# Read-backs, an index broadcast, flag reads and a low half moved in the last layer of a two-layer graph kernel

## The chip, the cores and the metric

The kernel runs on one NeuronCore of a Trainium2 chip. The metric is the device time of one execution in microseconds, as the median of several runs. The times of before are 1668.08, 1670.75 and 1672.67 us.

The engines are named as the profile names them: PE (TensorE matmuls) and PEld (its weight loads), DVE (VectorE), ACT (ScalarE), POOL (GpSimd), SP (SyncE). An engine name with a q (SPq, ACTq, POOLq) stands for its instruction queue where it issues a DMA.

## The reference

```python
# x: 4096 x 512, adj: 4096 x 4096 (sparse, weights 0.05 to 5.42, with a diagonal)
# layer 0: dense attention whose scores have the adjacency added twice
h = relu(layernorm(x))
q, k, v = h @ Wq + bq, h @ Wk + bk, h @ Wv + bv
x = x + softmax(q @ k.T / sqrt(512) + adj + adj) @ v
# layer 1: graph attention, 8 heads of 64, masked by (1 - adj) * -1e10
h = relu(layernorm(x))
wh = (h @ weight).reshape(n, 8, 64)
awh_i, awh_j = (wh * linear_i).sum(2), (wh * linear_j).sum(2)
e = leaky_relu(awh_i[:, None] + awh_j[None], 0.2) + ((1 - adj) * -1e10)[:, :, None]
out = einsum('ijh,jhf->ihf', softmax(e, axis=1), wh)
x = x + out.reshape(n, 512)
```

In layer 1 the mask is so large that a row's softmax picks the single neighbour whose adjacency value is largest, provided the gap to the second largest is large enough. The kernel computes a flag that says whether some row may break this. If it is clear, layer 1 is a gather: row i of the output is x1(i) + wh(argmax_j adj(i, j)). If it is set, a general branch does the full attention. With these inputs the gather branch runs.

## The kernel before

The 4096 rows are 32 tiles of 128 (NT = 32). A step of the main loop does three things at once: the scores of tile tq (bank = Q K^T in 8 blocks of 512 columns, PE at L1083, then DVE adds the adjacency), the product of tile ta with V ("AV(ta)": 8 products of 12 matmuls), and layer 1's projection of tile tl (`layer1`, 12 matmuls, wh = h1 @ weight). P is split in two f16 halves: ACT writes exp (L623) and the high half (L657), DVE the low half (L867), and SP transposes both by DMA (L350) into `work`. Split and transposed blocks rotate through 4 slots, so a high half waits for the transpose four blocks earlier (`pt_in`), and a transpose waits for the product four blocks earlier (`av_done`).

There is no scheduler: each engine runs its own instruction list in the order written, with semaphores between the lists. What the change touches is the end, after the last scores, where only AV(31) and layer 1 of tiles 30 and 31 are left:

- SP, `last_product`: the 8 transposes of AV(31), then the read of the argmax indices as one broadcast into `idx_row` (L414, the upper rows buffer) and 7 read-backs (`load_x1`, L372) that bring x1, the result of layer 0, from `out` into `ht`, where the keys have been until the last scores. The first 8 pairs of tiles were read back in the step before, pairs 8 to 14 are these seven. Each is 512 KB. Then the store of x1(31) (L365), the wait that all x1 stores have landed, the flag.
- ACT: the 8 high halves of AV(31), a copy of x1(30) that is kept (L670), the high half of the turned h1(30) (`turn_high`, L635), the eviction of wh(30) (L643) and its store (L675), then the same for tile 31 (L635, then L641 and L643), the flag.
- POOL: `first_gathers` issues the indirect gathers of wh rows for tiles 0 to 7 (L551) once wh(30) is in DRAM (`wh_out`); then `rsqrt` of tile 31 (L505, L507), then the gathers of tiles 8 to 31, one after the other.
- DVE, last step: x1(31) (L925), its statistics (L928, L931), `seed(0)` to `seed(2)`, the normalised x1(31) (L963), `seed(3)` to `seed(5)`, the low half of the turned h1(31) (L974), `make_one_hot` (L873), then `late` low (L1009), the flag. A seed (L901) adds gathered wh and x1 of a tile into one of 6 banks.
- PE: AV(31), in it the turn of h1(30) (L1157) after the product 1 and layer1(30) after product 2; five `open_bank` (L1166), the turn of h1(31), layer1(31), the flag, then for each tile two matmuls with the one-hot matrix (L1286) that put in the rows of wh(31), which weren't in DRAM when the gathers ran. ACT copies each bank out (L705), SP stores pairs of tiles (L474) and the last two singly (L478).

The flag is read by each of PE, ACT, DVE and SP with `general(eng)` (L221 to L224): a wait on `flag_ok`, a load of one value from SBUF into a register, then a comparison that `If` branches on.

Of the kernel before, what the change touches and what calls it, by code (L numbers as in the profile page):

```python
# [5 lines left out]
N, D, P = 4096, 512, 128  # L6
# [53 lines left out]
def build(nc, x, adj, wq, bq, wk, bk, wv, bv, w1, lin_i, lin_j, out):  # L60
# [10 lines left out]
    with ExitStack() as ctx:  # L71
# [149 lines left out]
        def general(eng):  # L221

            eng.wait_ge(flag_ok, 1)
            return eng.value_load(flag[0:1, 0:1], min_val=0, max_val=1) > 0  # L224

        LOOPS = NT // 2 - 1

# [15 lines left out]
        def main_phase(eng, step, counts=(), per=(), before=None, between=None):  # L243


            step(Tile(0, 0), None, None)
            step(Tile(0, 1), Tile(0, 0), None)
            step(Tile(0, 2), Tile(0, 1), Tile(0, 0))
            step(Tile(0, 3), Tile(0, 2), Tile(0, 1))
            with eng.Fori(1, LOOPS) as k:  # L250
                for c, n in zip(counts, per):
                    c.enter(k - 1, n)
                step(Tile(k, 2), Tile(k, 1), Tile(k, 0))
                step(Tile(k, 3), Tile(k, 2), Tile(k, 1))
            for c, n in zip(counts, per):
                c.leave(LOOPS - 1)
            if before:
                before()
            step(None, Tile(0, NT - 1), Tile(0, NT - 2))
            if between:  # L260
                between()
            step(None, None, Tile(0, NT - 1))


        @block.sync
        def _(sp):
# [104 lines left out]
            def load_x1(n):  # L371
                sp.dma_start(x1_all[:, 2 * n:2 * n + 2],  # L372
                             out_rows[2 * n:2 * n + 2].rearrange("t p n -> p t n")).then_inc(x1_in[n // 2], 16)

            def step(tq, ta, tl, load_adj=True, load_tt=True, load_back=False):
                for g in range(NB):
                    if load_back and g >= LAST_LAG:

                        sp.wait_ge(qk_done, NB * tq.t + g)
                        for n in range(2 * (g - LAST_LAG), 2 * (g - LAST_LAG) + 2):  # L380
                            load_x1(n)
# [20 lines left out]
            def last_product(ta, tl):  # L402
# [8 lines left out]
                sp.wait_ge(qk_done, NB * NT)  # L411
                sp.wait_ge(p_lo, NB * (NT - 1))
                sp.wait_ge(idx16_out, 16)
                sp.dma_start(idx_row, idx_dram.rearrange("t p -> (t p)").partition_broadcast(P)).then_inc(idx_row_in, 16)  # L414
                sp.wait_ge(x1_out, 16 * (NT - 2))
                for n in range(2 * LAST_LAG, NT // 2 - 1):
                    load_x1(n)
# [14 lines left out]
            last_product(Tile(0, NT - 1), Tile(0, NT - 2))  # L432
            last_layer1(Tile(0, NT - 1))
            sp.wait_ge(x1_out, 16 * NT)
            with sp.If(general(sp)):
# [131 lines left out]
        def _(act):  # L567
# [76 lines left out]

            def step(tq, ta, tl):
# [3 lines left out]
                for g in range(NB):  # L649
                    if ta is not None:  # L650
# [3 lines left out]
                        if not (isinstance(ta.t, int) and ta.t == 0 and g < SLOTS):  # L654
# [4 lines left out]
                            .then_inc(p_hi, 1)  # L659
                    if tl is not None and not turned(tl):  # L660
                        if g == 2:
                            h1_high(tl)
                        if g == 5:
                            wh_evict(tl)
# [12 lines left out]
            main_phase(act, step)  # L677

            with act.If(general(act)):
# [29 lines left out]
        def _(dve):  # L709
# [193 lines left out]
            def step(tq, ta, tl):  # L903
# [65 lines left out]
                if tl is not None and turned(tl):  # L969
                    if ta is None:  # L970
                        for t in range(3, SEEDS):
                            seed(t)
# [3 lines left out]
                    if ta is None:  # L976
                        make_one_hot()
                if tq is not None:
# [26 lines left out]
            main_phase(dve, step, (chain,), (2 * per_step,), before=all_argmax)  # L1005
# [6 lines left out]
            with dve.If(general(dve)):  # L1012
# [64 lines left out]
        def _(pe):  # L1077
# [158 lines left out]
            for t in range(SEEDS - 1):  # L1236
                open_bank(t)
            turn(ta)
# [3 lines left out]
            with pe.If(general(pe)):  # L1242
# [73 lines left out]
```

## Time and profile before

| | us |
|---|---|
| median of 3 runs | 1670.75 |
| the profiled execution | 1671.67 |
| its span in the profile | 1669.8 |
| PE busy | 1630.9 (98%) |
| DVE busy | 1029.6 (62%) |
| ACT busy | 445.1 (27%) |
| POOL busy | 169.9 (10%) |

The span is the time between the first and the last record; 1.9 us of the profiled execution lie around it. Busy shares are means over the whole span; the part that the change touches is the last 90 us, and there they say little. The profile's DMA share is the mean busy share of the core's 16 DMA engines, and it may pass 1 a little where packets of several queues overlap. PEclk is the clock that TensorE was granted, as a share of its upper level.

### The profile page before, as it was taken

Reading aid. Unit: us, or ns where it says so; the run is one execution under the profiler, and the core shown is the slowest. Engines: PE = TensorE matmul, PEld = TensorE weight load, DVE = VectorE, ACT = ScalarE, POOL = GpSimd, SP = SyncE. Lnnn points to the kernel's source line nnn. Section 1 sums busy time; section 2 is a strip of 40 time slices with the busy share of each in tenths; the row PEclk is TensorE's granted clock in tenths of the full one; section 3 lists DMA queues with packets and bytes.
Section 4 is the critical chain, followed back from the end, with each engine's and each line's share of the span. In section 5 each row is a group of like instructions: output and inputs, shape, how many; then the busy total and the mean of one; then the engine's idle time right before and its main releaser. Section 6 shows DMA issues by size and latency. Waiting matters only on the chain.

```text
span 1669.8 us, 24692 instructions
## 1 busy us (share of the span) xinstructions
PE 1630.9 (98%) x7476; PEld 738.1 (44%) x7476; DVE 1029.6 (62%) x2508; ACT 445.1 (27%) x975; POOL 169.9 (10%) x188
## 2 busy tenths in 40 slices
PE   7999999999999999999999999999999999999986
PEld 3344444444444444444444444444444444444432
DVE  6988586556555555666665656655655555556634
ACT  3133322222222222222222222222222222222314
POOL 2333300000000000000000000000000000000034
PEclk9999999999999999999999999999999999999997
DMA  7555455655555555555545555555555555555679
GB/s 239 126 145 145 132 154 125 125 123 121 121 122 118 124 124 132 132 132 130 125 121 128 119 130 132 122 129 119 118 121 121 118 124 121 132 132 126 178 233 353
DMA packets 414149, 232.52 MB, mean 139 GB/s; under 512 B 343968, under 2 KB 343968, under 8 KB 413984
## 3 DMA queue, kind: packets, MB, share of 16 engines
q1 hardware_dynamic: 411408, 223.43, 55.0%
q0 software_dynamic: 2560, 8.39, 1.4%
q8 instruction: 17, 0.28, 0.1%
q10 hardware_dynamic: 144, 0.26, 0.0%
q14 instruction: 20, 0.16, 0.0%
HBM read 115.08 MB, written 33.56 MB: 89 GB/s over the span
## 4 chain that ended last, share of the span: by engine, by line
PE 90%; DVE 5%; POOL 2%; issue 1%; DMA 1%; ACT 0%; POOLq 0%; SPq 0%; DVEq 0%; ACTq 0%
PE bank L1083 89%; POOL v L551 1%; DVE h1t L750 1%; DVE stats L727 1%; DVE rows L738 1%; DVE rows L743 1%; DMA v<-wh_scratch,idx_all 0%; POOL rstd L507 0%; PE bank L1096 0%; DMA v<-in_L_gnn_Wq_dram 0%; DVE wijf L800 0%; DVE v L755 0%; DMA h1t<-h1s 0%; DVE h1t L836 0%; DVE w1p L791 0%
## 5 line engine op out<-in xcount | busy, mean ns | idle before, releaser
L1083 PE MATMUL bank<-v,work 128*128 128x512 f16 x3072 | 693.5, 379 | 0.0
L1083 PE MATMUL bank<-ht,tb 128*128 128x512 f16 x3072 | 693.1, 379 | 0.0
L1083 PEld LDWEIGHTS bank<-ht,tb 128*128 128x128 f16 x3072 | 300.6, 98 | 362.5
L1083 PEld LDWEIGHTS bank<-v,work 128*128 128x128 f16 x3072 | 300.5, 98 | 362.1 <-DMA work<-gmat 0.3
L949 DVE CUSTOM_DVE_ANT_0 rows<-bank,rows 128x512 f32<-128x512 f32 x256 | 174.6, 682 | 345.9 <-PE bank L1083 345.8
L623 ACT ACTIVATE rows<-rows,shift 128x512 f32<-128x512 f32 x256 | 181.4, 709 | 408.5 <-DVE shift L959 408.5
L867 DVE SCALAR_TENSOR_TENSOR gmat<-rows,gmat 128x512 f16<-128x512 f32 x256 | 195.6, 765 | 3.6 <-ACT gmat L657 3.6
L943 DVE MAX8 cm<-rows 128x8 f32<-128x512 f32 x256 | 175.6, 686 | 0.2 <-DVE r_all L862 0.2
L946 DVE FIND_INDEX8 ci<-cm,rows 128x8 uint32<-128x512 f32 x256 | 175.3, 685 | 0.0
L657 ACT ACTIVATE gmat<-rows 128x512 f16<-128x512 f32 x256 | 154.8, 616 | 14.7 <-DMA work<-gmat 11.8
L643 ACT ACTIVATE whs<-bank 128x512 f32<-128x512 f32 x32 | 19.1, 597 | 405.6 <-PE bank L1083 405.6
L925 DVE SCALAR_TENSOR_TENSOR x<-bank,rinv,xt 128x512 f32<-128x512 f32 x32 | 24.0, 750 | 142.4 <-PE bank L1083 142.4
L505 POOL TENSOR_SCALAR rstd<-mv 128x1 f32<-128x1 f32 (+1 forms) x40 | 16.7, 418 | 888.7 <-DVE mv L931 839.6
L1083 PE MATMUL bank<-work,ht 128*128 128x512 f16 x384 | 86.6, 384 | 8.8 <-DVE v L755 5.6
L1083 PE MATMUL bank<-w1p,h1t 128*128 128x512 f16 x384 | 89.8, 384 | 4.6 <-DVE h1t L974 3.6
L542 POOL TENSOR_TENSOR xt<-xt,bvb 128x512 f32<-128x512 f32 x32 | 40.9, 1279 | 470.9 <-DMA xt<-in_x_dram 470.9
L1083 PE MATMUL bank<-ht,gmat 128*128 (+1 forms) x384 | 84.2, 379 | 0.0
L630 ACT ACTIVATE h1s<-xt 128x512 f16<-128x512 f32 x30 | 18.9, 630 | 205.3 <-DVE xt L963 205.3
L1083 PEld LDWEIGHTS bank<-work,ht 128*128 (+1 forms) x384 | 37.4, 99 | 57.4 <-issue 12.7
L1083 PEld LDWEIGHTS bank<-w1p,h1t 128*128 128x128 f16 x384 | 37.8, 99 | 51.6 <-DVE h1t L974 4.0
L1083 PEld LDWEIGHTS bank<-ht,gmat 128*128 128x128 f16 x384 | 37.6, 98 | 45.3
L623 ACT ACTIVATION_READ_ACCUMULATOR rows<-rows,shift 128x1 f32 x256 | 47.9, 187 | 0.0
(102 smaller groups left out, 677.9 us busy)
## 6 DMA issues: line engine op xcount, KB each, us to landing
rows<-in_adj_dram SPq DMA_DIRECT2D x256, 256.0 KB, 3.1
rows<-in_x_dram SPq DMA_DIRECT2D x8, 1024.0 KB, 6.2
tt_scratch<-rows SPq DMA_DIRECT2D x8, 1024.0 KB, 5.3
tb<-tt_scratch SPq DMA_DIRECT2D x32, 256.0 KB, 2.6
xt<-in_x_dram SPq DMA_DIRECT2D x32, 256.0 KB, 3.0
out_dram<-x SPq DMA_DIRECT2D x32, 256.0 KB, 3.5
wh_scratch<-whs SPq DMA_DIRECT2D x30, 256.0 KB, 3.3
ht<-out_dram SPq DMA_DIRECT2D x15, 512.0 KB, 7.1
```

The costliest lines, as they stand in the source:

```text
L505: step_n.inc(nc.gpsimd.tensor_scalar(rstd[:, 0:n], mv[:, 0:n, 1], EPS, None, op0=ALU.add))
L542: nc.gpsimd.tensor_tensor(xt[:, ta.par], xt[:, ta.par], bvb[:, :], ALU.add).then_inc(xb_ok, 1)
L623: nc.scalar.activation(rows[:, ta.par, g * BW:(g + 1) * BW], rows[:, ta.par, g * BW:(g + 1) * BW], ACT.Exp, scale=2.0, bias=shift[:, ta.pa ...
L630: nc.scalar.activation(h1s[:, 0], xt[:, tl.par], ACT.Relu).then_inc(h1_hi, 1)
L643: nc.scalar.activation(whs[:, :], wh_ps[:, :], ACT.Copy, scale=1.0 / W_UP).then_inc(wh_ok, 1)
L657: nc.scalar.activation(split[:, g % SLOTS, 0], rows[:, ta.par, g * BW:(g + 1) * BW], ACT.Copy, scale=P_UP)\
L867: nc.vector.scalar_tensor_tensor(split[:, g % SLOTS, 1], rows[:, ta.par, g * BW:(g + 1) * BW], P_UP, split[:, g % SLOTS, 0], ALU.mult, ALU ...
L925: nc.vector.scalar_tensor_tensor(x1[:, :], av_of(tl.t)[:, :], rinv[:, 0:1], xt[:, tl.par], ALU.mult, ALU.add).then_inc(x1_ok, 1)
L943: link(nc.vector.max(cm[:, g], s))
L946: nc.vector.max_index(ci[:, g], cm[:, g], s)
L949: nc.vector.tensor_tensor_reduce(s, qk_ps[g % 4][:, :], s, 1.0, LOWEST, ALU.add, ALU.max, bmax[:, g:g + 1]).then_inc(s_done, 1)
L1083: ins = nc.tensor.matmul(dst, a, b, start=first and n == 0 and m == 0, stop=last and n == len(cs) - 1 and m == 2)
```

## The change

Four edits:

1. The broadcast of the indices and the seven late read-backs go from SP's queue, behind the transposes of AV(31), to ACT's queue, among the high halves of AV(31): one read-back behind each of the high halves 2 to 6, then the broadcast, and two more read-backs behind high half 7.
2. PE, ACT, DVE and SP read the flag ahead of the last layer and only compare and branch where they read it before.
3. On SP, as a result, the store of x1(31) comes behind the flag read and no longer behind the read-backs.
4. DVE does the low half of the turned h1(31) and the one-hot matrix ahead of seeds 3 to 5.

```diff
         def general(eng):
             eng.wait_ge(flag_ok, 1)
-            return eng.value_load(flag[0:1, 0:1], min_val=0, max_val=1) > 0
+            return eng.value_load(flag[0:1, 0:1], min_val=0, max_val=1)
@@ SP: last_product
-                sp.wait_ge(qk_done, NB * NT)
-                sp.wait_ge(p_lo, NB * (NT - 1))
-                sp.wait_ge(idx16_out, 16)
-                sp.dma_start(idx_row, idx_dram.rearrange("t p -> (t p)").partition_broadcast(P)).then_inc(idx_row_in, 16)
-                sp.wait_ge(x1_out, 16 * (NT - 2))
-                for n in range(2 * LAST_LAG, NT // 2 - 1):
-                    load_x1(n)
...
             last_product(Tile(0, NT - 1), Tile(0, NT - 2))
+            ties = general(sp)
             last_layer1(Tile(0, NT - 1))
             sp.wait_ge(x1_out, 16 * NT)
-            with sp.If(general(sp)):
+            with sp.If(ties > 0):
@@ ACT
+            def read_back_late(g):
+                if g == 0:
+                    act.wait_ge(qk_done, NB * NT)
+                if 2 <= g < NB - 1:
+                    load_x1(act, 2 * LAST_LAG + g - 2)
+                if g == NB - 2:
+                    act.wait_ge(p_lo, NB * (NT - 1))
+                    act.wait_ge(idx16_out, 16)
+                    act.dma_start(idx_row, idx_dram.rearrange("t p -> (t p)").partition_broadcast(P)).then_inc(idx_row_in, 16)
+                if g == NB - 1:
+                    act.wait_ge(x1_out, 16 * (NT - 2))
+                    for n in range(2 * LAST_LAG + NB - 3, NT // 2 - 1):
+                        load_x1(act, n)
...
                             .then_inc(p_hi, 1)
+                        if tq is None:
+                            read_back_late(g)
...
-            main_phase(act, step)
-            with act.If(general(act)):
+            ties = main_phase(act, step, between=lambda: general(act))
+            with act.If(ties > 0):
@@ DVE
                 if tl is not None and turned(tl):
-                    if ta is None:
-                        for t in range(3, SEEDS):
-                            seed(t)
                     dve.wait_ge(h1_hi, tl.t + 1)
                     nc.vector.scalar_tensor_tensor(tile_of(h1t[:, 1]), turn_ps[:, :], 0.0, tile_of(h1t[:, 0]),
                                                    ALU.max, ALU.subtract).then_inc(h1_lo, 1)
                     if ta is None:
                         make_one_hot()
+                        for t in range(3, SEEDS):
+                            seed(t)
@@ PE
             for t in range(SEEDS - 1):
                 open_bank(t)
+            ties = general(pe)
             turn(ta)
             open_bank(SEEDS - 1)
             layer1(ta)
-            with pe.If(general(pe)):
+            with pe.If(ties > 0):
```

ACT's list at the end of AV(31), before. `gmat<-rows` is a high half, `h1t<-bank` the high half of a turned h1, `whs<-bank` the eviction of wh.

```order
L657 ACTIVATE gmat<-rows 128x512 [waits pt2_in,exp_done]
L657 ACTIVATE gmat<-rows 128x512 [waits pt3_in,exp_done]
L670 ACTIVATE ht<-x 128x512 [waits qk_done,x1_ok]
L635 ACTIVATE h1t<-bank 128x512 [waits wh_mm,turn_mm]
L643 ACTIVATE whs<-bank 128x512 [waits wh_out,wh_mm]
L675 DMA wh_scratch<-whs 128x512 [waits wh_ok]
```

The same stretch of ACT's list in the changed kernel, where `ht<-out_dram` is a read-back and `rows<-idx_scratch` the broadcast:

```order
L667 ACTIVATE gmat<-rows 128x512 [waits pt2_in,exp_done]
L230 DMA ht<-out_dram 128x2x512
L649 DMA rows<-idx_scratch 128x4096 [waits idx16_out,p_lo]
L667 ACTIVATE gmat<-rows 128x512 [waits pt3_in,exp_done]
L230 DMA ht<-out_dram 128x2x512 [waits x1_out]
L230 DMA ht<-out_dram 128x2x512
L682 ACTIVATE ht<-x 128x512 [waits qk_done,x1_ok]
L630 ACTIVATE h1t<-bank 128x512 [waits wh_mm,turn_mm]
L638 ACTIVATE whs<-bank 128x512 [waits wh_out,wh_mm]
L687 DMA wh_scratch<-whs 128x512 [waits wh_ok]
L224 TENSOR_LOAD flag [waits flag_ok]
```

Ahead of the kept copy and the turned high half of tile 30 there now stand four more DMA issues, and the store of wh(30) follows them on the same queue.

DVE's list in the last step before, from the statistics of x1(31) (`bank<-v,ht` is a seed):

```order
L931 BN_AGGR mv<-stats 128x2 [waits dve_step]
L901 TENSOR_TENSOR bank<-v,ht 128x512 [waits opened,x1_0_in,gath0_in] x3
L963 TENSOR_SCALAR xt<-x,mv,rstd 128x512 [waits rstd1_ok]
L901 TENSOR_TENSOR bank<-v,ht 128x512 [waits opened,x1_0_in,gath0_in]
L901 TENSOR_TENSOR bank<-v,ht 128x512 [waits opened,x1_1_in,gath1_in] x2
L974 SCALAR_TENSOR_TENSOR h1t<-bank,h1t 128x512 [waits h1_hi]
L873 TENSOR_SCALAR rows<-rows,pcol 128x4096 [waits idx_row_in]
L1009 SCALAR_TENSOR_TENSOR h1s<-bank,h1s 128x512 [waits wh_ok,late_hi]
L224 TENSOR_LOAD flag [waits flag_ok]
```

And in the changed kernel:

```order
L943 BN_AGGR mv<-stats 128x2 [waits dve_step]
L913 TENSOR_TENSOR bank<-v,ht 128x512 [waits opened,x1_0_in,gath0_in] x3
L975 TENSOR_SCALAR xt<-x,mv,rstd 128x512 [waits rstd1_ok]
L983 SCALAR_TENSOR_TENSOR h1t<-bank,h1t 128x512 [waits h1_hi]
L885 TENSOR_SCALAR rows<-rows,pcol 128x4096 [waits idx_row_in]
L913 TENSOR_TENSOR bank<-v,ht 128x512 [waits opened,x1_0_in,gath0_in]
L913 TENSOR_TENSOR bank<-v,ht 128x512 [waits opened,x1_1_in,gath1_in] x2
L1021 SCALAR_TENSOR_TENSOR h1s<-bank,h1s 128x512 [waits wh_ok,late_hi]
```

The low half no longer stands behind the two seeds that wait for `gath1_in`, the gathers of tiles 4 to 7. POOL's list is the same in both kernels.

## Rows read from the trace of the kernel before

**Rows 1.** The page: the chain by engine; DMA issues, KB each, us to landing.

```profile
PE 90%; DVE 5%; POOL 2%; issue 1%; DMA 1%; ACT 0%; POOLq 0%; SPq 0%; DVEq 0%; ACTq 0%
...
out_dram<-x SPq DMA_DIRECT2D x32, 256.0 KB, 3.5
```

**Rows 2.** The chain of work from the end of AV(31): start us, us, what.

```profile
1598.70 18.14 PE bank L1083 x84
...
1619.27 0.93 POOL rstd L507
...
1620.39 1.53 POOL v L551
...
1651.40 7.81 DMA v<-wh_scratch,idx_all
```

**Rows 3.** Windows: us, busy us by engine (PE to POOL), PEclk, DMA share, GB/s.

```profile
1586.00:1604.50 18.50, 18.50 (x91) 8.85 (x90) 8.86 (x23) 7.47 (x16) 0.79 (x2) 1.00 0.56 115
...
1608.00:1632.00 24.00, 15.21 (x63) 6.25 (x61) 8.15 (x13) 1.68 (x3) 17.86 (x18) 0.86 1.03 369
1632.00:1640.00 8.00, 6.27 (x16) 2.25 (x17) 2.19 (x4) 2.98 (x5) 6.14 (x7) 0.57 0.88 268
1640.00:1662.50 22.50, 18.60 (x76) 6.92 (x73) 15.16 (x24) 16.11 (x27) 9.71 (x10) 0.87 1.03 389
1662.50:1669.80 7.30, 0.00 (x0) 0.00 (x0) 0.00 (x0) 0.01 (x1) 0.00 (x0) 0.50 0.81 314
```

**Rows 4.** Timeline, AV(31): start, us, engine, line, operation [idle before <-releaser].

```profile
1596.36 0.63 ACT L657 ACTIVATE gmat<-rows 128x512 f16<-128x512 f32 x1 [2.40 <-DMA work<-gmat]
...
1598.74 0.60 ACT L635 ACTIVATE h1t<-bank 128x512 f16<-128x512 f32 x1 [1.22 <-PE bank L1157]
1599.37 0.69 DVE L974 SCALAR_TENSOR_TENSOR h1t<-bank,h1t 128x512 f16<-128x512 f32 x1 [0.91 <-ACT h1t L635]
...
1601.13 2.75 PE L1083 MATMUL bank<-w1p,h1t 128*128 128x512 f16 x12
...
1604.55 0.39 ACTq L675 DMA_DIRECT2D wh_scratch<-whs  x1
1607.63 1.24 POOL L551 DMA_INDIRECT v<-wh_scratch,idx_all  x1 [11.56 <-issue]
```

**Rows 5.** Timeline, the last layer; the same columns.

```profile
1616.70 0.95 POOL L551 DMA_INDIRECT v<-wh_scratch,idx_all  x1 [0.30 <-issue]
...
1618.96 0.22 POOL L505 TENSOR_SCALAR rstd<-mv 128x1 f32<-128x1 f32 x1 [1.32 <-DVE mv L931]
...
1622.18 0.60 ACT L635 ACTIVATE h1t<-bank 128x512 f16<-128x512 f32 x1 [17.66 <-PE bank L1157]
...
1625.21 0.68 DVE L974 SCALAR_TENSOR_TENSOR h1t<-bank,h1t 128x512 f16<-128x512 f32 x1
...
1625.95 4.43 PE L1083 MATMUL bank<-w1p,h1t 128*128 128x512 f16 x12 [3.59 <-DVE h1t L974]
...
1631.60 0.69 DVE L1009 SCALAR_TENSOR_TENSOR h1s<-bank,h1s 128x512 f16<-128x512 f32 x1 [4.44 <-ACT whs L643]
...
1633.73 2.72 PE L1286 MATMUL bank<-h1s,rows 128*128 128x512 f16 x6 [3.35 <-issue]
```

**Rows 6.** Line L350, the one transpose issued right behind two read-backs (1563.8): landing.

```profile
DMA to landing us min/median/max: 6.3/6.3/6.3
```

**Rows 7.** Line L350, all transposes from 1562 to 1608: landing.

```profile
DMA to landing us min/median/max: 3.0/3.1/6.3
```

**Rows 8.** Line L372, the 15 read-backs: issue ns min/median/max, first and last start.

```profile
L372 SPq DMA_DIRECT2D ht<-out_dram x15: 439/525/3656, 1562.7 to 1612.6; - x15
```

**Rows 9.** Line L551, the 32 gathers: landing.

```profile
DMA to landing us min/median/max: 4.0/6.7/8.7
```

**Rows 10.** DMA issues from 1600 on: KB each, median us to landing.

```profile
out_dram<-v SPq DMA_DIRECT2D x2, 256.0 KB, 6.7
wh_scratch<-whs ACTq DMA_DIRECT2D x1, 256.0 KB, 2.1
```

More of the change, by code:

```diff
@@ L223, in general, with load_x1 @@
             eng.wait_ge(flag_ok, 1)
-            return eng.value_load(flag[0:1, 0:1], min_val=0, max_val=1) > 0
+            return eng.value_load(flag[0:1, 0:1], min_val=0, max_val=1)
         LOOPS = NT // 2 - 1
+        def load_x1(eng, n):
+            eng.dma_start(x1_all[:, 2 * n:2 * n + 2],
+                          out_rows[2 * n:2 * n + 2].rearrange("t p n -> p t n")).then_inc(x1_in[n // 2], 16)
         def av_of(t):
@@ L259, in main_phase @@
             step(None, Tile(0, NT - 1), Tile(0, NT - 2))
-            if between:
-                between()
+            said = between() if between else None
             step(None, None, Tile(0, NT - 1))
+            return said
         @block.sync
@@ L369, in send_wh @@
                 sp.dma_start(wh_rows[tl.t], whs[:, :]).then_inc(wh_out, 16)
-            def load_x1(n):
-                sp.dma_start(x1_all[:, 2 * n:2 * n + 2],
-                             out_rows[2 * n:2 * n + 2].rearrange("t p n -> p t n")).then_inc(x1_in[n // 2], 16)
             def step(tq, ta, tl, load_adj=True, load_tt=True, load_back=False):
@@ L380, in step @@
                         for n in range(2 * (g - LAST_LAG), 2 * (g - LAST_LAG) + 2):
-                            load_x1(n)
+                            load_x1(sp, n)
                     if ta is not None:
@@ L410, in last_product @@
                         send_x1(tl)
-                sp.wait_ge(qk_done, NB * NT)
-                sp.wait_ge(p_lo, NB * (NT - 1))
-                sp.wait_ge(idx16_out, 16)
-                sp.dma_start(idx_row, idx_dram.rearrange("t p -> (t p)").partition_broadcast(P)).then_inc(idx_row_in, 16)
-                sp.wait_ge(x1_out, 16 * (NT - 2))
-                for n in range(2 * LAST_LAG, NT // 2 - 1):
-                    load_x1(n)
             def last_layer1(tl):
@@ L1003, in all_argmax @@
                 nc.vector.tensor_reduce(red[:, 0:1], gap_all[:, :], AX.X, ALU.min, negate=True).then_inc(red_ok, 1)
-            main_phase(dve, step, (chain,), (2 * per_step,), before=all_argmax)
+            ties = main_phase(dve, step, (chain,), (2 * per_step,), before=all_argmax,
+                              between=lambda: general(dve))
             dve.wait_ge(late_hi, 1)
@@ L1010, in _ @@
                                            ALU.mult, ALU.subtract).then_inc(late_lo, 1)
-            with dve.If(general(dve)):
+            with dve.If(ties > 0):
                 gen = Count(gen_step)
```

## The prediction

> **What bounds the kernel.** I read the page's chain first: 90% of the span is PE's [rows 1], and up to 1616.8 us the matmuls run without a gap. The change can't make them fewer. What it can change is the 53 us behind the end of AV(31), so I read the chain of waits there [rows 2]. It goes from the last product over x1(31) and its statistics to POOL's rsqrt, and from there not to the engines that the change speeds up: POOL issues the gathers of tiles 8 to 31 one after another, the first at 1620.39, the last at 1651.40, 31 us for 24 of them. The last lands 7.8 us after its issue, then one seed, the two matmuls, ACT's copy and the last store end the program. The next view is the table of windows [rows 3]. It shows what stretches the two landings in that chain: from 1608 to 1632 the DMA share is 1.03, and again from 1640 to 1662.5, at 389 GB/s. Between them, from 1632 to 1640, it is 0.88 at 268 GB/s, with PE at 0.57 of its clock. So there are two limits in the tail: POOL's sequence of gathers, which sets when the last data come, and the bytes, which set how long a transfer takes.
>
> **What the moved DMAs free.** A read-back is 512 KB (0.52 MB), 1.35 us at 389 GB/s, seven are 9.4 us; the broadcast is 1.05 MB, 2.7 us. These 12.1 us of DMA work leave the stretch from 1608 to 1632. But nothing on the chain waits for bytes there: POOL's gathers are spaced by its own issue (0.95 us and 0.30 us between [rows 5]). The relief counts only through the stores, which can begin earlier, and through what they leave over at the end.
>
> **What the moved low half and flag give.** On the way to that first matmul, the turned high half of tile 31 ends on ACT at 1622.78, but its low half starts on DVE at 1625.21, behind two seeds that wait for gathers [rows 5]. Moved ahead, it starts at about 1622.8: 2.4 us. The one-hot matrix and seeds 3 to 5 then lie beside layer1(31)'s 4.43 us. Between the end of `late` low (1631.60 + 0.69 = 1632.29) and PE's start at 1633.73 lie 1.44 us, and PE's idle time of 3.35 us there has no releaser but issue [rows 5]: flag load and branch. I take 1.3 us of the 1.44 away; the bounds are 0, if the branch is all of it, and 1.44. On ACT, DVE and SP the load falls into waits (ACT has 17.66 us ahead of 1622.18), so I cost it at nothing; if the load were slow there, ACT's cover of 17 us would have to be gone first. The first one-hot matmul could thus start at 1633.73 − 2.4 − 1.3 = 1630.0.
>
> **What that is worth (C).** At 1662.5, where the last store is issued, 7.3 us × 314 GB/s = 2.3 MB are still to be moved [rows 3], and so the two single stores take 6.7 us to land [rows 10]. Starting the stores 2.4 us earlier (1630.0 plus the delay A below) puts 2.4 × (389 − 194) = 0.5 MB ahead, where 194 GB/s is 0.262 MB per 1.35 us (31.01 us / 23), what the gathers alone move. Fewer slow matmuls from 1632 to 1640 may give a third of 8 × (389 − 268) = 1.0 MB. That is 0.8 MB or 2.0 us: C = −2.0 us. Its bounds are 0 (the queue is as full as before) and −3.2, since a store of the same size lands in 3.5 us in the main loop [rows 1].
>
> **The last gather's landing (B).** 7.8 us before, 4.0 at best in this kernel, 8.7 at worst [rows 2, 9]. Stores that begin earlier keep the DMA engines as full as before while gather 31 flies. I take B = −0.3, bounds −3.8 and +0.9.
>
> **What the moved DMAs cost (A).** They now stand in front of two things on ACT. The first is the turned high half of tile 30. ACT's high half 7 starts at 1596.36, when transpose 3 of AV(31) has landed; the broadcast and read-back 12 fit into the 2.40 us of idle time ahead of it [rows 4]. Behind it come two more issues of 0.525 us each, the median of the read-backs [rows 8]. A transpose lands 3.1 us after its issue when alone and took 6.3 us behind two read-backs [rows 6, 7]; I take +1.4 of the possible +3.2. The slack is ACT's 1.22 us ahead of 1598.74 and 1.07 us between the low half's end (1600.06) and layer1(30) on PE (1601.13) [rows 4]. 1.4 + 1.05 − 2.29 = 0.2 us by which AV(31) ends later; the bounds are 0 and 2.0.
>
> The second is the store of wh(30), issued at 1604.55 on the same queue and landed in 2.1 us; the first gather starts 1 us later, at 1607.63 [rows 4, 10]. From 1586 to 1604.5 the DMA share is 0.56 [rows 3], which leaves 18.5 × 0.44 = 8.1 us for 12.1 us of work. 4.0 us would be left over in front of the store, none if the share counts waits as work; I take 2.2. Of that, POOL's own slack takes 1.1 us: gather 7 ends at 1617.65, the rsqrt starts at 1618.96, with 0.2 us of hand-over [rows 5]. So the rsqrt of tile 31 and all 24 gathers behind it come 1.1 us late. A = 0.2 + 1.1 = +1.3 us, bounds 0 and 4.9. Everything in the chain of [rows 2] behind that point shifts with A.
>
> The Trainium skill says in "DMA: Bandwidth & Descriptors", section "Issuing engines are not separate DMA queues", that DMAs started by the scalar, sync and gpsimd engines run on the same 16 DMA engines and interleave, so that another issuing engine saves only issue time. By that rule ACT's queue adds no room beside the transposes, and the 12.1 us must fit into what they leave, which is how A is worked out; if the queues had room of their own, A would be 0 and the sum 1.3 us less.
>
> **The sum.** The rest of the edits is hidden: SP's store of x1(31) is waited for by nobody before SP's own first output store. A + B + C = +1.3 − 0.3 − 2.0 = −1.0 us. The profiled execution took 1671.67 us, so the same one would take 1670.7; the median of the three runs is 0.9 us lower, and I set the forecast on it: 1670.75 − 1.0 = 1669.8 us.
>
> **Rivals.** *Faster: the moved DMAs fit.* If the transposes leave room, wh(30) lands as before and A = 0. Then the bytes are ahead everywhere: B = −2.0 (halfway to the best landing), C = −3.2. Sum −5.2, 1665.5 us. For it speaks the low share of 0.56, against it that 12.1 us don't go into 8.1. Chance 0.17.
>
> *Slower: ACT's issues stall.* On SP the read-backs took 0.44 us to issue at first, 3.66 us at the most [rows 8], the last of a row of seven. If ACT is held up so at its last two, by 4.9 us (3.66, and an estimated third of that for the one before) in place of 1.05, layer1(30) waits 1.4 + 4.9 − 2.3 = 4.0 us with PE idle; after such an idle time PE ran 12 matmuls in 4.43 us in place of 2.75 [rows 4, 5], 1.7 us more; and the store of wh(30) adds 1.5. A = 7.2, with C = −1.5 the sum is +5.7: 1676.5 us. It decides from A = 7 on. Against it: the seven are spread over 13 us here, and stood in a row there. Chance 0.09.
>
> *The flag read gives nothing.* If the 1.44 us are the branch itself, the first one-hot matmul comes 1.1 us earlier and not 2.4, C is −0.7, the sum +0.3: 1671.1 us. That part of the change then doesn't do what it is for. Chance 0.14. The Trainium skill says in "Runtime: NRT & Kernel Launch", section "Instruction fetch mechanics", that a taken branch out of the prefetched window forces a DMA fetch before execution goes on; by that rule the flag's place matters little, since the branch stays where it was.
>
> **How the numbers follow.** The forecast, 1669.8 us, has the remaining 0.60. A measurement of this kernel can tell 0.3% (5.0 us) from no change. The forecast and the third rival lie within that: 0.74. The first rival lies just beyond, faster: 0.17; the second beyond on the other side: 0.09. The range: the fast rival's time is its lower end, 1665.0 with half a microsecond for the runs' spread; above, A near its bound of 4.9 with C = −1.5 gives +3.1, which is 1674.0. Outside lie the slow rival and half of the fast one's tail, under 2 in 10.
>
> **What would show it.** POOL's first gather at about 1610 and its rsqrt of tile 31 at about 1620.3 show A; at 1607.6 and 1619.0 they show the first rival. The turned low half of tile 31 directly behind ACT's high half shows the moved low half. PE's idle time with issue as its only releaser ahead of the one-hot matmuls, 3.35 us before, tells whether the flag's place mattered. The landing of the last two stores, 6.7 us before, shows C; that of gather 31 shows B. A gap in AV(31) ahead of layer1(30) shows the cost on ACT, and one of over 3 us the slow rival. The forecast is wrong if POOL's 24 gathers are not what ends last, or if they go faster or slower than 1.35 us each.

## The result: 12 us slower, and the profile after

The changed kernel takes 1682.42 us (median of 5 runs, 1680.60 to 1686.63) where the kernel before takes 1670.09 us (5 runs, 1668.08 to 1672.67). The ratio is 1.0075, 95% interval 1.0057 to 1.0093. The prediction, 1669.8 us and within 0.3% of before, was wrong, and its range (up to 1674.0) doesn't hold the time.

The profiled execution took 1683.05 us, its span 1681.2. PE's timeline from the last product of the tile ahead of AV(31) on (start, us, engine, line, operation [idle before <-releaser]):

```profile
1589.72 7.93 PE L1095 MATMUL bank<-v,work 128*128 128x512 f16 x36
1598.98 0.63 PE L1169 MATMUL bank<-ident,xt 128*128 128x128 f32 x4 [1.32 <-DVE xt L975]
...
1604.35 2.75 PE L1095 MATMUL bank<-w1p,h1t 128*128 128x512 f16 x12 [2.15 <-issue]
1606.93 2.75 PE L1095 MATMUL bank<-v,work 128*128 128x512 f16 x12
1612.75 2.76 PE L1095 MATMUL bank<-v,work 128*128 128x512 f16 x12 [3.07 <-DMA work<-gmat]
1621.48 9.47 PE L1095 MATMUL bank<-v,work 128*128 128x512 f16 x36 [5.96 <-DMA work<-gmat]
...
1637.77 4.67 PE L1095 MATMUL bank<-w1p,h1t 128*128 128x512 f16 x12 [0.99 <-DVE h1t L983]
1644.41 2.12 PE L1299 MATMUL bank<-h1s,rows 128*128 128x512 f16 x6 [1.97 <-DVE h1s L1021]
```

The first of these rows as it was before:

```profile
1590.33 7.93 PE L1083 MATMUL bank<-v,work 128*128 128x512 f16 x36
```

Before, PE worked on from there without a gap [rows 2, 4]: AV(31), counted here with that one product ahead of it and with layer1(30) in it, ran from 1590.33 to 1616.84, 26.5 us. Now it runs from 1589.72 to 1630.95 (1621.48 + 9.47), 41.2 us. That is 14.7 us more: 12.5 of waits (1.32 + 2.15 + 3.07 + 5.96), and after the last of them 36 matmuls in 9.47 us in place of 7.93. Behind AV(31) the tail is shorter, 50.2 us to the end of the span in place of 53.0. 14.7 − 2.7 is 12.0; the span grew by 11.4, and the rest lies ahead of AV(31).

Two of the four waits, 3.07 and 5.96 us, have a transpose as their releaser. The other two go back to late transposes by way of ACT. The 1.32 us end a chain that starts with a transpose which landed 7.56 us after its issue at 1584.39 and held up a high half on ACT until 1592.03. The 2.15 us stand ahead of layer1(30): the turned high half of tile 30 follows on ACT behind a high half that waited 5.87 us for a transpose, and behind two issues that took 1.30 us together. Three of the transposes of AV(31) by themselves (line L355: issue ns, start; who waited; us from issue to landing):

```profile
L355 SPq DMA_TRANSPOSE work<-gmat x1: 3208/3208/3208, 1596.7 to 1596.7; - x1
...
  PE bank L1095: 3.1, 1
...
DMA to landing us min/median/max: 16.0/16.0/16.0
...
L355 SPq DMA_TRANSPOSE work<-gmat x1: 1864/1864/1864, 1600.1 to 1600.1; - x1
...
  PE bank L1095: 6.0, 1
...
DMA to landing us min/median/max: 21.3/21.3/21.3
...
L355 SPq DMA_TRANSPOSE work<-gmat x1: 12997/12997/12997, 1602.3 to 1602.3; - x1
...
DMA to landing us min/median/max: 20.3/20.3/20.3
```

Before, the eight transposes of AV(31) landed in 3.0 or 3.1 us (3.1 is the median of [rows 7]). The second thing that suffers is the store of wh(30), behind the read-backs on ACT's queue. The chain of waits goes through it:

```profile
1607.76 14.15 DMA wh_scratch<-whs
1622.05 0.88 issue
1622.93 1.24 POOL v L546
...
1633.08 0.52 POOL rstd L500
...
1634.73 1.08 POOL v L546
...
1665.53 7.65 DMA v<-wh_scratch,idx_all
```

The store landed in 2.1 us before [rows 10]. POOL's first gather is 15.3 us later than before (1607.63 [rows 4]), its rsqrt of tile 31 14.1 us later (1618.96 [rows 5]). Both delays lead to this rsqrt, and they come out even. It needs the statistics of x1(31), which DVE ends at 1632.87, 1.9 us behind AV(31), and it stands behind the eight first gathers on POOL, the last of which ends at 1632.95:

```profile
1632.00 0.95 POOL L546 DMA_INDIRECT v<-wh_scratch,idx_all  x1 [0.30 <-issue]
...
1632.69 0.18 DVE L943 BATCH_NORM_AGGREGATE mv<-stats 128x2 f32<-128x6 f32 x1 [0.16 <-DVE stats L940]
...
1633.08 0.51 POOL L500 TENSOR_SCALAR rstd<-mv 128x1 f32<-128x1 f32 x1
```

So here either delay would have brought the rsqrt to 1633 us without the other. The windows say what the DMA engines did meanwhile (columns as in [rows 3]):

```profile
1600.00:1604.00 4.00, 2.19 (x11) 0.78 (x8) 1.17 (x3) 1.75 (x3) 0.00 (x0) 1.00 1.32 190
1604.00:1608.00 4.00, 3.65 (x17) 1.69 (x18) 0.73 (x4) 0.60 (x1) 0.00 (x0) 1.00 1.30 72
...
1616.00:1620.00 4.00, 0.00 (x0) 0.00 (x0) 0.00 (x0) 0.00 (x0) 0.00 (x0) 0.72 1.25 209
1620.00:1624.00 4.00, 2.52 (x6) 0.89 (x7) 0.00 (x0) 0.00 (x0) 1.07 (x1) 0.50 0.87 113
```

They are booked as busier than ever (1.30) and move 72 GB/s. In [rows 3] a share of 1.03 stood beside 369 and 389 GB/s. So the time is not lost to bytes. In PE's clock column 0.72 is the mean of a stretch in which PE did nothing, and 0.50, the lower level, is what it was granted from 1620 to 1624, where its 5.96 us of idle time end: the granted clock fell during the idle time, and the 36 matmuls behind it began at the lower level.

### The profile page after: what moved, and what is told of

It is laid out like the page before. It is cut to its first block, busy times and chain, and to the rows that moved or that the text cites. A ratio compares the mean times of both kernels' runs of the same rounds, so it can differ in the third digit from the quotient of the medians.

```text
span 1681.2 us, 24691 instructions
## 1 busy us (share of the span) xinstructions
PE 1631.3 (97%) x7476; PEld 737.2 (44%) x7476; DVE 1030.8 (61%) x2508; ACT 444.7 (26%) x975; POOL 170.5 (10%) x188
## 4 chain that ended last, share of the span: by engine, by line
PE 87%; DVE 5%; DMA 2%; POOL 2%; issue 1%; ACT 0%; SPq 0%; POOLq 0%; DVEq 0%; ACTq 0%
PE bank L1095 87%; POOL v L546 2%; DVE h1t L762 1%; DMA wh_scratch<-whs 1%; DVE stats L739 1%; DVE rows L750 1%; DVE rows L755 1%; DMA v<-in_L_gnn_Wk_dram 0%; DMA v<-wh_scratch,idx_all 0%; DMA work<-gmat 0%; POOL rstd L502 0%; DVE work L803 0%; DVE wijf L812 0%; DVE v L767 0%; DMA h1t<-h1s 0%
```

## The experiments

**Theory and rivals after the result.** The theory: the copies that ACT issues are in flight beside the transposes on SP's queue, and the two kinds hinder each other by far more than their bytes would explain. The rivals: the copies are simply too many for the stretch, whatever the queue; the broadcast alone is to blame, because all its partitions read the same 8 KB; ACT is held up by issuing; the flag reads or the moved low half cost something. ACT's stall, the slow rival on record, falls by the trace alone: its issues took 0.35 to 0.90 us each here, and PE waited for DMAs.

**Which edit.** The first kernel leaves out all the moved copies and keeps the flag reads and the low half:

```diff
-                        if tq is None:
-                            read_back_late(g)
```

(with the broadcast and the read-backs behind the transposes on SP, as before).

> The changed kernel without its moved DMAs: the broadcast and the read-backs stand on SP behind the transposes as before; the flag is read ahead of the last layer and the low half stands ahead of seeds 3 to 5. All theories of the loss expect no wait inside AV(31) here. The first one-hot matmul comes 2.4 us (low half) and 1.4 us (flag) earlier than before, at 1630 us in the span. If the end follows that start: 1666.5 us. If the end follows the gathers and the stores' queue, as forecast: 1.5 to 2.5 us under before, 1668 us. If neither: 1670 us.

Measured: 1669.42 us beside 1669.82, ratio 1.0003 (0.9994 to 1.0012). AV(31) has no gap. The first one-hot matmul starts 13.6 us after AV(31)'s end in place of 16.9, and nothing comes of it at the end of the kernel. The opposite kernel makes the moves alone:

```diff
-            ties = general(pe)
...
-            with pe.If(ties > 0):
+            with pe.If(general(pe) > 0):
```

(the same on the other engines, and seeds 3 to 5 ahead of the low half).

> The eight moved copies stand on ACT's queue as in the changed kernel, while the flag reads and the last low half stand where they stood before. My theory, that the copies in flight on ACT's queue beside the transposes on SP's are the whole loss: 1682 to 1686 us, since the two other edits alone gave 1669.4 beside 1669.8 of the kernel before and the end follows POOL's gathers; PE waits of 3 us and more for work<-gmat in AV(31), and the first one-hot matmul comes 3 us later behind AV(31) than in the changed kernel. The rival, that the loss comes from the flag reads ahead of layer1(31) or needs both kinds of edit together: 1670 to 1674 us, transposes landing in under 9 us.

Measured: 1686.39 us (1677.30 to 1687.29), beside 1670.62, ratio 1.0101 (1.0084 to 1.0118). So the moves alone cost what the whole change costs, or a little more. The profiled execution happens to be the fastest, 1677.30 us, and so says little of the other four (1685.80 to 1687.29); in it the transposes of AV(31) landed in 4.3 to 10.4 us and the one-hot matmuls started 16.0 us behind AV(31)'s end. The expected PE wait of 3 us and more for one transpose isn't in it, the longest is 1.22 us. The store of wh(30) landed in 5.4 us there, and POOL's rsqrt of tile 31 started at 1626.64, right behind the eighth gather (1626.60): in this execution the store is what ends last.

**Which copies.** Broadcast back on SP behind the transposes, all seven read-backs on ACT:

```diff
-                if g == NB - 2:
-                    act.wait_ge(p_lo, NB * (NT - 1))
-                    act.wait_ge(idx16_out, 16)
-                    act.dma_start(idx_row, ...)
```

> The changed kernel with the index broadcast alone back on SP's queue behind the last transpose of AV(31); the seven read-backs stay on ACT's queue. Theory 1 (the broadcast is what holds the transposes up): transposes 4 to 7 of AV(31) land in under 8 us instead of 16 to 21, PE waits under 2 us inside AV(31), the time is 1668 to 1671 us. Theory 2 (the amount: 12.1 us of copies beside transposes are too much): 9.4 of the 12.1 us are still there, three quarters of the loss stays, about 1679 us. Theory 3 (two queues: any copy on another queue beside a transpose slows it out of proportion): the same, about 1679 us, and the transposes still land in over 12 us.

Measured: 1672.53 us beside 1669.82, ratio 1.0018 (1.0006 to 1.0030). Transposes land in 3.1 to 8.4 us, AV(31) takes 31.2 us. And the other way round, the broadcast alone on ACT:

```diff
-                if 2 <= g < NB - 1:
-                    load_x1(act, 2 * LAST_LAG + g - 2)
...
-                if g == NB - 1:
-                    act.wait_ge(x1_out, 16 * (NT - 2))
-                    for n in range(2 * LAST_LAG + NB - 3, NT // 2 - 1):
-                        load_x1(act, n)
```

> The changed kernel with the seven read-backs back on SP's queue behind the last transpose of AV(31); only the broadcast stays on ACT's queue. Theory 1 (the broadcast): PE still waits 6 us or more inside AV(31), transposes land in over 10 us, 1677 to 1682 us. Theory 2 (the amount): 2.7 us of copies are little, under 1 us of waiting, 1668 to 1671 us. Theory 3 (two queues): the transposes issued within the broadcast's flight are late by some 3 to 5 us, of which the slack of about 5 us takes all, 1669 to 1672 us.

Measured: 1671.15 us, ratio 1.0011 (1.0001 to 1.0020). One transpose lands in 7.0 us, the broadcast in 6.0. The two halves cost 2.7 and 1.3 us, the whole 12.3: the cost isn't the sum of its parts. Differences of 1 to 3 us are small beside the spread of the kernel before (1666.66 to 1672.64 us in this set), and the lower ends of their intervals lie close to 1; the upper ends, 1.0030 and 1.0020, are 5.0 and 3.3 us, far below 12.3.

**Which queue.** The same eight copies in about the same stretch (issued from 1582.8 to 1599.3, in the changed kernel from 1583.6 to 1601.4), but by SP among the transposes, so that all stand in one queue:

```diff
             def last_product(ta, tl):
                 for g in range(NB):
                     transpose(ta, g)
...
+                    if g < 5:
+                        load_x1(sp, 2 * LAST_LAG + g)
+                    if g == 4:
...
+                        sp.dma_start(idx_row, ...)
+                    if g == 5:
...
+                        load_x1(sp, 2 * LAST_LAG + 5)
+                        load_x1(sp, 2 * LAST_LAG + 6)
```

> The same copies at the same places of AV(31), but issued by SP among the transposes: one read-back behind each of transposes 0 to 4, then the broadcast, two read-backs behind transpose 5; ACT issues none. Theory 1 (the broadcast): as slow as the changed kernel from transpose 5 on, 1678 to 1682 us. Theory 2 (the amount): the same 12.1 us of copies, about 1682 us. Theory 3 (two queues): in one queue a transpose only waits for what stands ahead of it, 1.3 us per read-back and 2.7 for the broadcast, landings of 4 to 8 us, within the slack: 1667 to 1671 us.

Measured: 1671.21 us, ratio 1.0018 (1.0008 to 1.0027). All transposes from 1575 to 1612:

```profile
L355 SPq DMA_TRANSPOSE work<-gmat x9: 1233/1252/3897, 1578.9 to 1604.1; - x9
DMA to landing us min/median/max: 3.0/4.6/8.6
```

The copies are the same and the loss is a tenth, so "too many for the stretch" falls. What is left is the store of wh(30), which here too stands beside the copies: issued at 1601.03, it lets POOL's first gather start only at 1608.59. Before, 3.1 us lay between the two [rows 4]; that is the second term of A, with next to nothing of the first (PE waits 0.33 us for a transpose).

**What in the copies.** Three kernels change one thing in the changed kernel. The last two read-backs go back to SP, behind its transposes:

```diff
-                if g == NB - 1:
-                    act.wait_ge(x1_out, 16 * (NT - 2))
-                    for n in range(2 * LAST_LAG + NB - 3, NT // 2 - 1):
-                        load_x1(act, n)
```

> The changed kernel with its last two read-backs (13 and 14, behind high half 7) on SP behind the last transpose; read-backs 8 to 12 and the broadcast stay on ACT. Neither the broadcast alone nor the read-backs alone cost more than 3 us, both together 12. If it takes the broadcast and read-backs in flight at once (theory A, overlap of these two with transposes on the other queue): the first overlap, broadcast with transpose 4, is still there, but nothing is behind the broadcast; transposes 5 and 6 land in under 9 us, 1671 to 1674 us. If the broadcast behind five read-backs is enough (theory B, the amount ahead): transposes still take 16 us and more, 1679 us or above.

Measured: 1677.96 us, ratio 1.0046 (1.0028 to 1.0065), but the seven runs lie anywhere from 1671.76 to 1683.91, over both of the outcomes named above and the gap between them. The profiled execution is the slowest one; three of its transposes take 16.9 to 19.2 us. The same kernel can lose little or all.

A plain copy of 1 MB, 8 KB a partition from a row of its own, takes the broadcast's place on ACT, and the broadcast goes out on SP behind the transposes (the copy is added work):

```diff
-                    act.dma_start(idx_row, idx_dram.rearrange("t p -> (t p)").partition_broadcast(P)).then_inc(idx_row_in, 16)
+                    act.dma_start(pre[:, 0:N // 2], adj_rows[NT - 1][:, 0:N // 2]).then_inc(plain_in, 16)
```

> The changed kernel with another copy in the broadcast's place on ACT: 1 MB from the adjacency, 8 KB a partition, each partition from another address; the broadcast itself comes on SP behind the last transpose. If one source address read by all 128 rows is what makes the broadcast slow beside transposes: 1671 to 1674 us, transposes land in under 9 us. If its size or its 8 KB rows are: as slow as the changed kernel, 1680 us or above, transposes at 16 us and more.

Measured: 1680.43 us, ratio 1.0066 (1.0043 to 1.0089); two transposes take 13.6 us. So the broadcast's single source is not needed for the loss. The broadcast in four pieces of 2 KB a partition:

```diff
-                    act.dma_start(idx_row, idx_dram.rearrange("t p -> (t p)").partition_broadcast(P)).then_inc(idx_row_in, 16)
+                    for k in range(4):
+                        act.dma_start(idx_row[:, k * 1024:(k + 1) * 1024],
+                                      idx_dram[8 * k:8 * k + 8].rearrange("t p -> (t p)").partition_broadcast(P))\
+                            .then_inc(idx_row_in, 16)
```

> The changed kernel with the broadcast on ACT in four DMAs of 2 KB a partition instead of one of 8 KB; same bytes, same source, same place. If the 8 KB rows block the transposes' small packets: transposes 4 to 6 land in under 9 us, 1671 to 1674 us. If the amount or the one source does it: 1680 us or above.

Measured: 1675.00 us (1673.19 to 1678.34), ratio 1.0039 (1.0026 to 1.0053). The worst transpose takes 11.3 us. With its long rows the broadcast costs some 7 us more, yet 5 us are lost without them. (Four DMAs in place of one also push the two read-backs behind them back by about 1 us, so the length of the rows is not the only thing that differs.)

Then the five read-backs ahead of the broadcast go back to SP, and the broadcast stays on ACT with the two behind it:

```diff
-                if 2 <= g < NB - 1:
-                    load_x1(act, 2 * LAST_LAG + g - 2)
```

> Only the broadcast and the two read-backs behind it (pairs 13 and 14) stand on ACT's queue; the five ahead of them (pairs 8 to 12) go out on SP behind the last transpose. If the first five matter only by making transposes late and bunching them before the broadcast goes out (with them alone the transposes landed in 3.1 to 8.4 us, 1672.5 us in all): 1671 to 1673 us, the broadcast landing in 6 to 9 us, no PE wait of 3 us for a transpose. If the broadcast with any copies behind it is enough: 1677 to 1683 us, transposes landing in 15 us and more.

Measured: 1671.72 us, ratio 1.0011 (1.0001 to 1.0020), transposes at most 6.7 us. The three copies that come last in AV(31) do little harm where no transpose was late before them.

**The transpose alone against the copies.** So far many transposes and many copies were in flight together. The next kernel keeps all eight copies on ACT's queue, but issues them behind the store of wh(30):

```diff
-                        if tq is None:
-                            read_back_late(g)
...
                         act.dma_start(wh_rows[tl.t], whs[:, :]).then_inc(wh_out, 16)
+                        for g in range(NB):
+                            read_back_late(g)
```

> All eight moved copies stay on ACT's queue, but ACT issues them only behind the store of wh(30), when every transpose of AV(31) has landed. My theory, that copies on ACT's queue cost only while transposes are in flight on SP's: no PE wait for work<-gmat in AV(31), which takes 26.5 us again, and 1669 to 1671 us in all. The rival, that ACT's queue is itself slow with these copies, or that the instructions hurt ACT or the late work on it (the turn of tile 31 and the one-hot pieces then stand behind eight issues of 0.4 to 0.9 us): the copies land in 12 us and more each, gathers 8 to 31 or turn(31) start 3 us and more later behind AV(31), and 1673 to 1680 us.

Measured: 1682.09 us (1678.55 to 1684.46), ratio 1.0078 (1.0054 to 1.0102). My theory's number, 1669 to 1671, missed by 11 us, because the premise was wrong: ACT issues the copies from 1601.41 on, but SP issued the last transpose only at 1603.0. One transpose met them, and that was enough. Its row:

```profile
L355 SPq DMA_TRANSPOSE work<-gmat x1: 1615/1615/1615, 1603.0 to 1603.0; - x1
...
  PE bank L1095: 12.3, 1
...
DMA to landing us min/median/max: 19.9/19.9/19.9
```

The DMA queues of this kernel, in windows from 1612 to 1616 and from 1616 to 1620 (packets, MB, share of the 16 engines' time; q1 is SP's queue, q10 ACT's, q0 the gathers'):

```profile
q10 hardware_dynamic: 249, 0.83, 55.1%
q0 software_dynamic: 210, 0.67, 42.9%
q1 hardware_dynamic: 249, 0.06, 7.1%
...
q10 hardware_dynamic: 206, 0.82, 51.8%
q0 software_dynamic: 207, 0.69, 43.7%
q1 hardware_dynamic: 207, 0.05, 6.0%
```

This is the clearest view of the study. In the second window the three queues moved 206, 207 and 207 packets, and in the single microsecond from 1616 to 1617 they moved 33, 33 and 33: they take turns, one packet each. From 1609 to 1622 the counts of the transpose and of the copies differ by no more than 2 in any microsecond. A packet of the transpose is short (6.0% of 64 us over 207, 19 ns); in the second window one of the copies takes 161 ns and one of the gathers 135, so that a turn there costs 19 + 161 + 135 = 315 ns. The view of the stretch from 1603 to 1624 counts 1056 packets for this transpose, 66 on each of 16 engines if they are spread evenly.

66 turns of 315 ns would be 20.8 us. That this comes close to the 19.9 measured is luck, since not all of the stretch is like this window. From 1604 to 1608 the queues moved:

```profile
q10 hardware_dynamic: 593, 1.14, 87.1%
q1 hardware_dynamic: 11, 0.00, 0.3%
```

By the packets in the trace, the transpose moved its first only 4.4 us after its issue and landed 15.5 us after that, 234 ns a turn. The transpose issued at 1601.39 in the kernel before had its first packet after 1.2 us and landed 1.9 us after that. So of the 16.8 us by which this one is late, 13.6 lie in the stretch where the queues take turns, and 3.2 ahead of its first packet. What held it back there is open: the engines had gaps then (their share was 0.87 from 1604 to 1608, and 1.01 to 1.07 in the windows from 1608 to 1620). The bytes flow well meanwhile (391 GB/s in both windows), and PE waits 12.29 us for a transpose of 0.26 MB.

If it is the copies in flight beside the transpose, whatever the mechanism in detail, one wait must cure it. ACT waits for the landing of the last transpose before its first copy:

```diff
                         act.dma_start(wh_rows[tl.t], whs[:, :]).then_inc(wh_out, 16)
+                        act.wait_ge(pt_in[(NB - 1) % SLOTS], 16 * (NB // SLOTS * NT))
                         for g in range(NB):
                             read_back_late(g)
```

> As the kernel whose eight copies stand on ACT's queue behind the store of wh(30), with one wait more on ACT ahead of them, for the landing of the last transpose of AV(31); that transpose was issued behind the copies there and landed only after 19.9 us, its packets one to one with theirs (207, 206 and 207 packets of the three queues in 4 us). If copies on ACT's queue cost only by standing in flight with a transpose on SP's: the last transpose lands in 3.0 to 3.3 us, no PE wait for work<-gmat, AV(31) takes 26.5 us, and 1669 to 1671 us. If the copies on ACT's queue slow what comes behind (the gathers, the turn of tile 31, the one-hot pieces, which wait for the broadcast): AV(31) takes 26.5 us all the same but the end comes later, 1673 to 1680 us.

Measured: 1670.54 us (1667.49 to 1671.64), beside 1670.43, ratio 1.0000 (0.9990 to 1.0009). The last transpose and PE's timeline:

```profile
L355 SPq DMA_TRANSPOSE work<-gmat x1: 1232/1232/1232, 1606.7 to 1606.7; - x1
...
DMA to landing us min/median/max: 3.1/3.1/3.1
```

```profile
1603.83 13.11 PE L1096 MATMUL bank<-v,work 128*128 128x512 f16 x60
...
1623.76 4.58 PE L1096 MATMUL bank<-w1p,h1t 128*128 128x512 f16 x12 [0.99 <-DVE h1t L984]
1633.45 2.74 PE L1300 MATMUL bank<-h1s,rows 128*128 128x512 f16 x6 [5.11 <-DVE h1s L1022]
```

AV(31) takes 26.5 us again (from 1590.44 to 1616.94). The same copies on the same queue, a few microseconds later, cost nothing: the medians of the two kernels lie 11.5 us apart, and one wait is all that differs. The copies themselves are as late as in the kernel without the wait (the first five land in 4.9 to 13.6 us, the broadcast in 16.9), the one-hot matmuls start 3 us later than they could (5.11 us of idle time and not 1.97), and neither reaches the end.

**A version that might gain.** Four read-backs go out on SP behind transposes 0 to 3, the rest behind the last transpose, with flag and low half as changed:

```diff
                     transpose(ta, g)
...
+                    if g < 4:
+                        load_x1(sp, 2 * LAST_LAG + g)
```

> Flag read ahead and low half ahead as in the changed kernel; read-backs 8 to 11 on SP behind transposes 0 to 3 of AV(31), the broadcast and read-backs 12 to 14 behind the last transpose; ACT issues none. One queue, so each transpose waits only for the copy ahead of it (1.4 us, landing 4 to 5 us), and nothing is in flight when wh(30) is stored. Expected: no wait inside AV(31), first gather as in the kernel before, the last stores' landing shorter by 1 to 2 us: 1667 to 1669 us. If copies among transposes cost anyway: 1671 us.

Measured: 1668.88 us, ratio 0.9995 (0.9986 to 1.0004). PE has no gap in AV(31), transposes land in 5.7 us at most, the store of wh(30) in 2.1. It is the best median of the study, but not to be told from the kernel before.

## Why the prediction was wrong, step by step

**The step that failed is the first part of A**: "A transpose lands 3.1 us after its issue when alone and took 6.3 us behind two read-backs [rows 6, 7]; I take +1.4 of the possible +3.2". The price was read from a transpose behind two copies in its own queue, and taken as a bound for transposes beside copies in another. In place of +3.2 at most the runs show up to +18 (21.3 us). From that follow the 14.7 us by which AV(31) grew, where A had 0.2 and at most 2.0. The kernel whose store of wh(30) landed in 2.1 us as before, and whose last transpose alone was late, lost as much (1682.09 us): this part is enough for the whole loss. Three things were missed in it:

- The price went by turns and not by bytes, as far as it could be counted. The prediction asked whether 12.1 us of copies fit into the 8.1 that the transposes leave. Where a single transpose met the copies, its 0.26 MB had some 66 turns to go through on each engine, and each turn held a packet of every other queue at work: 13.6 of its 16.8 us. How much of the changed kernel's own loss is turns is not measured.
- It feeds on itself. A late transpose makes ACT's high half late (ACT waited 4.80 and 5.87 us for transposes, and not 2.40 as in [rows 4]), so the following transposes are issued in a bunch, and SP stood 13.0 us at one issue. That the halves cost 2.7 and 1.3 us and the whole 12.3, and that the kernel without the last two read-backs lands anywhere between 1671.8 and 1683.9 us, fits this. No run takes the feedback away by itself, so it is argued, not shown.
- Some of it is not turns at all. From 1604 to 1608 in the changed kernel the view of the queues gives:

```profile
DMA  9969009900900900910480090059009009009008
...
q10 hardware_dynamic: 31, 0.23, 85.2%
q1 hardware_dynamic: 225, 0.06, 44.6%
```

85.2% of 64 us over 31 packets, nearly all of the broadcast, is 1.76 us for one; with the broadcast alone on ACT (from 1594 to 1598, 135 packets, 95.1%) it was 0.45 us. The transposes' packets take 127 ns here, 19 where one transpose met the copies. The row of slices shows the engines running in bursts, with next to no packet started between them. What holds them is open. In the kernel where one transpose met the copies, the broadcast's packets took 0.33 us in the mean and 0.71 at most, so turns alone don't bring it about.

**The second part of A** (the store of wh(30) behind the copies, 2.2 us of at most 4.0) had the right mechanism and the wrong size: the store took 14.2 us in place of 2.1, 12.1 more, and three times its bound, since the copies ahead of it in its queue were themselves held up (they landed after 15.0 to 19.7 us). In the changed kernel it brings POOL's rsqrt to the same moment as the first part does, and in the profiled execution with the moves alone it is what ends last. The run with all copies on SP shows it at a gap of 7.6 us between store and gather in place of 3.1.

**B** held: the last gather lands 7.65 us after its issue (7.8 before, 7.5 forecast), and POOL's 24 gathers run from 1634.73 to 1665.53, 30.8 us for 31.0 before. That POOL's sequence sets the end held too, in all runs.

**C** held in size in the changed kernel: the last two stores land in 4.8 us (median of the two), 6.7 before [rows 10]: −1.9 for −2.0. But there the gathers began late, too. Where nothing else was changed, the flag reads and the low half gave 0.4 us less at the median, which is no difference that can be told from none. Of its parts, the low half works as forecast: it follows ACT's high half directly (1636.99 to 1637.03), and PE waits 0.99 us for it where it waited 3.59 [rows 5]. The flag is not settled. The gap between the late low half and the one-hot matmuls shrank from 1.44 us to 0.05, as forecast; but in the kernel with the moves alone, which reads the flag at its old place, it is 0.06 us too (the low half ends at 1638.15, PE starts at 1638.21). So the 1.44 us of the one trace before aren't shown to be the flag's, and the third rival, with the branch as their cause, has no support either, since the branch stands in all of these kernels.

**The rivals.** *The moved DMAs fit* is refuted by the landings. *ACT's issues stall* had the right sign and the wrong place: a queue did stall on issues, for 13.0 us, but it was SP's. The range's upper end rested on A's bound of 4.9 and fell with it. Of the two rules weighed, that on the queues (the Trainium skill, "DMA: Bandwidth & Descriptors", "Issuing engines are not separate DMA queues") says that DMAs of several engines run on the same 16 DMA engines and interleave. The trace agrees: the packets of the three queues interleave one by one and together take 101 to 105% of the 16 engines' time in the two windows. The error was to cost the interleaving by bytes. The rule on the instruction fetch (the Trainium skill, "Runtime: NRT & Kernel Launch", "Instruction fetch mechanics") would have left a gap at the branch. The trace of the changed kernel leaves room for 0.05 us there and that of the moves alone for 0.06; the 1.44 us of the kernel before, with the same branch, stay unexplained.

## What to carry to other kernels

Before a copy is moved to another engine's queue to begin earlier, count the packets of what PE waits for and not only its bytes: here a transpose of 1056 short packets lost a turn per packet to each of the other queues that had work. Keep such copies in the queue of the critical DMA (1.4 us lost here), or hold them until the last critical one has landed; here one wait was worth 11.5 us. Look, too, at what stands behind the moved copies in their new queue: the store of wh(30) took 14.2 us there in place of 2.1. And a bound from the nearest row is a bound only for the same arrangement: the 6.3 us were those of one queue.

## What was new about the hardware

- Three DMA queues with work took turns packet by packet (206, 207 and 207 packets in 4 us, 33, 33 and 33 in 1 us), whatever the packets' length. A transpose of 1056 packets took 19.9 us beside copies and gathers, 3.1 us without them; 13.6 us of the difference lie where the queues took turns, 3.2 ahead of its first packet.
- The same eight copies cost 1.4 us in one queue with the transposes and 12.3 us in a second one.
- A high DMA share beside a low rate (1.30 at 72 GB/s, against 1.03 at 389) marked the stretch in which packets were held up; a share alone can't tell work from waiting.
- In that stretch a packet of the broadcast took 1.76 us in the mean, against 0.45 us with the broadcast alone on ACT's queue. The cause is open.
- One program, the changed kernel without its last two read-backs on ACT, gave times from 1671.8 to 1683.9 us over seven runs; a single timing there would mislead.
